# A graph network kernel: the shifted edge block stored with its slots innermost

## The edit

`xnegT` is a view of `xneg`'s memory in which word (f, k) lies at f * 30 + k. ScalarE writes slot k into it, 96 words at a distance of 30 words; before, it wrote 96 neighbouring words. The maximum reads the 30 slots of a feature as neighbouring words; before, they lay 96 words apart. The read of `xblk` by the shift and everything else stay. The path for nodes of more edges than two blocks hold, which this data does not need, keeps its layout.

```diff
@@ -158,6 +158,7 @@
         d32 = xneg[:, :, :].rearrange("p k f -> p (k f)")[:, 0:NU * J].bitcast(i32)
+        xnegT = xneg[:, :, :].rearrange("p k f -> p (k f)").rearrange("p (f k) -> p f k", k=K)
         xneg_row = xneg[:, :, :].rearrange("p k f -> p (k f)")
@@ -516,7 +517,7 @@
                 for k in range(q * step, min(K, (q + 1) * step)):
-                    last = nc.scalar.activation(xneg[:, k, :], xblk[r][:, k, :], ACT.Identity,
+                    last = nc.scalar.activation(xnegT[:, :, k], xblk[r][:, k, :], ACT.Identity,
                                                 bias=neg[:, r, k:k + 1])
@@ -1050,7 +1051,7 @@
             def block_max(n, r):
                 dve.wait_ge(neg_done, 2 * n + r + 1)
-                reduce(part[:, r, 1, :], xneg[:, :, :].rearrange("p k f -> p f k"), AX.X, ALU.max).then_inc(neg_used, 1)
+                reduce(part[:, r, 1, :], xnegT, AX.X, ALU.max).then_inc(neg_used, 1)
```

## What the kernel has to compute

```
h = relu(layernorm(x))
agg  = segment_sum(h[src], dst)                 # layer 0: rows gathered by source node
x = x + lstm_like(relu(agg @ W_rel + b_rel + h @ W_root))
h = relu(layernorm(x))
out1 = segment_sum(edge_attr, dst)              # 96 features per edge
out2 = segment_max(edge_attr, dst)              # 0 where a node has no edge
out3 = out1 / max(count, 1)
x = x + h + relu(concat(h, out1, out2, out3, u) @ W1 + b1) @ W2 + b2
```

## Baseline

| | |
|---|---|
| time, median of 3 runs | 2527.6 us (2527.49 to 2527.88) |
| the profiled execution: its time, its span | 2526.98 us, 2525.0 us |
| mean granted TensorE clock | 0.939 of full |
| busy: PE, DVE (VectorE) | 2040.6 us (81%), 2023.5 us (80%) |
| busy: ACT (ScalarE), POOL (GpSimd) | 1701.8 us (67%), 1671.3 us (66%) |
| maxima, `part<-xneg` | 98, 508.6 us |
| sums, `part<-xblk` | 98, 506.6 us |
| shifts, `xneg<-xblk,neg` | 2940, 812.5 us |

### One profiled run, no edit

The page is one execution under the profiler, slowest core; times in us unless marked ns, Lnnn a source line. Parts: engine busy times, 40 slices in busy tenths (PEclk is TensorE's granted clock), DMA queues, the critical chain, the costliest instruction groups (busy, mean ns, idle before and its releaser), DMA issues.

```text
span 2525.0 us, 59178 instructions
## 1 busy us (share of the span) xinstructions
PE 2040.6 (81%) x15756; PEld 1928.3 (76%) x15757; DVE 2023.5 (80%) x3115; ACT 1701.8 (67%) x5995; POOL 1671.3 (66%) x1741
## 2 busy tenths in 40 slices
PE   0035988988888888898898888988988988888887
PEld 0025878878878888788888888878878878888887
DVE  8937788888888888887887878888888888888883
ACT  3416777777777777767767767767767777777773
POOL 5767766766767766766666666666667766667720
PEclk9996999999999999999999999999989999999999
DMA  8757544544544444444444444444544544444420
GB/s 155 230 185 213 167 141 134 164 147 138 164 144 145 159 146 152 147 140 154 144 139 146 153 139 141 157 139 137 160 140 141 161 147 142 154 142 148 156 89 10
DMA packets 185620, 373.08 MB, mean 148 GB/s; under 512 B 87292, under 2 KB 120444, under 8 KB 175628
## 3 DMA queue, kind: packets, MB, share of 16 engines
q0 software_dynamic: 92512, 330.35, 41.7%
q1 hardware_dynamic: 85950, 35.58, 5.7%
q10 hardware_dynamic: 7120, 6.71, 0.8%
HBM read 389.48 MB, written 12.85 MB: 159 GB/s over the span
## 4 chain that ended last, share of the span: by engine, by line
DVE 37%; issue 35%; DVEq 15%; PE 8%; POOL 3%; ACT 2%; DMA 1%; POOLq 0%; ACTq 0%
DVE part L1061 10%; DVE xblk L1057 6%; DVEq L1041 4%; DVEq L248 3%; PE acc L675 3%; POOL rows L432 2%; DVEq L1032 2%; DVEq L1033 2%; DVE pv L1041 2%; PE pF L675 2%; PE pB L675 2%; PE pTA L675 1%; DVE lnb L886 1%; DVEq L1036 1%; DVE agg L1033 1%
## 5 line engine op out<-in xcount | busy, mean ns | idle before, releaser
L432 POOL DMA_INDIRECT rows<-hsplit,sidx x1568 | 1490.0, 950 | 679.1 <-issue 441.4
L519 ACT ACTIVATE xneg<-xblk,neg 128x96 f32<-128x96 f32 x2940 | 812.5, 369 | 219.8 <-DVE part L1053 145.7
L675 PE MATMUL acc<-rows,hot 128*128 128x256 f16 x3920 | 577.3, 314 | 322.0 <-DVE agg L1033 269.9
L675 PEld LDWEIGHTS acc<-rows,hot 128*128 x3920 | 489.6, 150 | 390.8 <-issue 340.5
L675 PE MATMUL pB<-h1T,Wih 128*128 128x128 f32 x4704 | 565.4, 280 | 2.8 <-ACT zT L597 2.1
L675 PEld LDWEIGHTS pB<-h1T,Wih 128*128 128x128 f32 x4704 | 554.5, 197 | 5.2 <-issue 3.9
L1053 DVE TENSOR_REDUCE part<-xneg 128x96 f32<-128x2880 f32 x98 | 508.6, 5190 | 35.7 <-ACT xneg L519 16.0
L1061 DVE TENSOR_REDUCE part<-xblk 128x96 f32<-128x2880 f32 x98 | 506.6, 5170 | 0.0
L532 ACT ACTIVATE xblk<-xblk,mask 128x96 f32<-128x96 f32 x1470 | 399.8, 361 | 0.0
L566 ACT ACTIVATE gio<-pB,gb 128x128 f32<-128x128 f32 x588 | 172.3, 364 | 299.3 <-PE pB L675 294.0
L675 PE MATMUL pB<-featT,W1e 96*128 96x128 f32 x2352 | 280.7, 276 | 0.1
(11 more groups left out here) (151 smaller groups left out, 1744.4 us busy)
## 6 DMA issues: line engine op xcount, KB each, us to landing
rows<-hsplit,sidx POOLq DMA_INDIRECT x1568
Wih<-in_x SPq DMA_DIRECT2D x7, 896.0 KB, 8.8
xa<-in_x SPq DMA_DIRECT2D x49, 128.0 KB
xf<-in_x SPq DMA_DIRECT2D x49, 128.0 KB
out<-ob SPq DMA_DIRECT2D x49, 128.0 KB
hsplit<-W ACTq DMA_DIRECT2D x4, 896.0 KB, 7.0
sidx<-in_src SPq DMA_DIRECT2D x196, 4.0 KB
Wih<-in_wih SPq DMA_DIRECT2D x3, 1024.0 KB, 6.3
```

The source lines that it names most:

```text
L432: pool.indirect_dma_start(rows[q % 2][:, j, :], None, hsplit, bass.IndirectOffsetOnAxis(ap=sidx[:, q, j:j + 1], axis=0)).then_inc(rows_in[ ...
L519: last = nc.scalar.activation(xneg[:, k, :], xblk[r][:, k, :], ACT.Identity, bias=neg[:, r, k:k + 1])
L675: return nc.tensor.matmul(o, l, r, start=a, stop=b)
```

## Timing with the edit

The kernel now needs 7.4% less time.

The changed kernel takes 2341.87 us (2339.33 to 2344.09, 4 runs) beside 2527.74 us (2527.49 to 2529.22, 4 runs) of the kernel before on the same chip: 186 us less, a ratio of 0.9263 (95% interval 0.9247 to 0.9279). The profiled execution took 2339.33 us, its span is 2337.5 us, and the granted clock is 0.98, where it was 0.939.

A forecast was written before the change was run, and what follows sets the result against it. The prediction took VectorE to set the pace, at about 47.8 us a tile, with GpSimd's gathers capping the gain; 2527.6 - 204 + 20 gave about 2344 us, range 2300 to 2430.

The forecast's parts named there:

- The price of a word: VectorE's maximum over 2880 words: 5190 ns, 1.80 ns a word, falls to 3.1 us, near the in-order multiply's 1.10 ns a word.
- a pause at each of the 96 outputs: Rival on VectorE's maximum: cost is per output word, it stays 5.2 us, kernel takes 2552 us; slower was given 0.10.
- The term was 204 us: VectorE's maxima: 2.1 us off each of 98, 4.2 us a tile, 204 us in all.
- The scattered store of ScalarE: ScalarE's 2940 shifts writing 120 bytes apart: 70 ns more each if so, its work a tile from about 35 to some 39 us.
- let most of the fill hide: ScalarE's block fill: 2.1 us longer, mostly hidden in the 2.7 us before the maximum at 1220.44.
- The cap by GpSimd: GpSimd's row and block gathers: 42.7 us of issues a tile cap the gain; 4.2 us a tile just fits.
- The give-back of 20 us: Gathers and fills that now arrive late: about 0.4 us a tile, 20 us, returned from the gain.

## Review

### Why the prediction was right, and where two of its terms missed

**The main cause.** The maximum over 2880 words a partition fell from 5190 to 3153 ns because it reads neighbouring words, and both maxima of a tile lay in the chain of waits, where each showed as a piece of about 4.1 us of "issue" that shrank to 1.3 and 2.1 us. Reading in order with the old store gave 2336.86 us; storing scattered with the old read gave 2532.96 us beside 2528.77 of the kernel before; the changed kernel takes 2341.87 us, 186 us less than before. So the gain comes from the read alone.

**The price of a word.** The prediction put the new maximum at 3.1 us, from the multiply over as many words in order, and rivalled it with a pause at each of the 96 outputs. It takes 3153 ns with the same 96 outputs, so there is no such pause. The term was 204 us (98 times its 2.1 us would be 206) and measured 199.6. What matters is whether the next word is near: 2 words apart (8 bytes) the maximum took 3153 ns, 4 words apart (16 bytes) 5381 ns, 96 words apart (384 bytes) 5190 ns. The Trainium skill, "SBUF — State Buffer", section "Specifications (TRN2)", gives SBUF 16-byte lines and says that at least two hits a line are needed for full bandwidth; the measured distances agree: two words of a line are read at 8 bytes apart, and one at 16 and at 384.

**The scattered store of ScalarE.** The prediction added 70 ns a shift and let ScalarE's work grow from 35 to 39 us a tile. This step missed: a shift's record is 101 ns longer (470 for 369), but 16 in a row take 4.46 us for 4.36, some 6 ns each. The busy time of all shifts rose by 30 us (812.5 to 842.6), and that of ScalarE as a whole by 6.9 us (1701.8 to 1708.7), so it still has 34.9 us a tile. The 70 ns were an assumption, and they stood in the rate, where the change is in the length of the record. Little hung on it: the prediction let most of the fill hide, and with the store scattered and the read as before the kernel took only 0.16% longer.

**The cap by GpSimd.** The prediction counted 42.7 us of issues a tile (its own terms make 42.6) and said that the gain just fits. That held: GpSimd's issues now take 32 x (0.956 + 0.30) + 2 x (1.008 + 0.30) = 42.8 us a tile, against a tile of 43.3 us (the 98 maxima, two a tile, start over 2098.3 us, which is 48.5 tiles). The tile of 47.8 us that the prediction read in the kernel before was one of its long ones; by the same count (2286.1 us) the mean was 47.1 us, so the room above the issues was 4.4 us. GpSimd's waits for TensorE fell from 227.9 to 33.1 us. With the sum read in order as well, VectorE lost another 213 us and the kernel only 9. With one gather of eight left out the changed kernel took 2312 us: GpSimd, or the traffic that it starts, holds back 30 us of the gain.

**The give-back of 20 us.** The prediction gave back 20 us for gathers and fills that arrive late, and nothing for anything else. This term was put together wrongly, though its net size is near: 200 - 186 = 14 us. Several larger pieces stand behind it. One was not foreseen: TensorE's clock. In 17 of the 42 tiles looked at, the stretch of 16 matmuls ahead of the dense stage ran at a granted clock of 0.50 to 0.54 (1.2 GHz all or nearly all the time) in 3.43 to 3.60 us, and VectorE's wait for the result behind it was 1.1 us longer than elsewhere; in the changed kernel the stretch takes 1.94 us at 1.00, and no tile waits longer. VectorE's waits there fell by 19.5 us in all. Against it, leaving out one row gather of eight made the changed kernel 30 us faster (26.1 us between the profiled executions), and the unchanged sums take 7.8 us more (5249 for 5170 ns each; why stays open). By VectorE's rows the account nearly closes: 199.6 + 19.5 - 7.8 - 26.1 = 185.2 us, beside 187.5 us between the two profiled spans. So the closeness of 2344 to 2341.87 us owes something to misses that cancel: that part of the match is luck.

**Which block gives what.** With block 0 alone in the new layout the kernel took 105 us less; the second block added 81 us. Each takes 100 us off VectorE. With block 0 alone the wait behind TensorE's stretch was already 17.3 of the 19.5 us shorter; with the second, GpSimd's waits for TensorE went from 126.8 to 33.1 us and VectorE's short instructions grew.

**What stays open.** How GpSimd's pace reaches VectorE. Between the changed kernel and the run with one gather of eight left out, 14.6 of 26.1 us are busy time of VectorE and 11.5 us idle time. The mask operation, a short instruction of VectorE over a block's 30 slots, alone makes 11.3 us of it: it takes 355 ns on the mean where it took 241, and 239 again with one gather fewer. All 46 masks of over 0.40 us start 0.47 to 0.59 us into an issue of GpSimd, and in half of the 46 the issue is longer too (1.02 to 1.04 us for 0.95). With the sum read in order as well, GpSimd was as busy and the mask took 255 ns, so a busy GpSimd is not enough for a long mask; where in the issue it falls counts. The Trainium skill, "GPSIMD: programming the Q7 cores", section "Limitations", says that GpSimd shares an SBUF port with VectorE; these rows agree with it and don't show it. Whether the idle time comes from rows that arrive late was not tried. What lowers TensorE's clock in those 17 tiles is open too: behind 2.56 us of idleness it once ran the same stretch at full pace.

### What to carry to other kernels

- Give a VectorE reduction 4-byte words that lie at most 8 bytes apart, and let the engine with slack do the scattered store: here the far read cost 65% more on 2880 words and the scattered store next to nothing (12 bytes apart was not tried). Judge a pipelined store by how long a row of instructions takes, not by the length of one.
- Ahead of taking time off the pacing engine, add up the issues of the next one per tile. Here that number (42.7 us) stood 4.4 us under the mean tile of 47.1 us, a saving of 4.1 us still arrived almost whole, and a second one of the same size brought 9 us in all.

### What the runs showed of the hardware

- Reading 2880 float32 words a partition in a reduction: 3153 ns at steps of 1 and 2 words, 5381 ns at 4 words, 5190 ns at 96. In order, the duration is steady (3152 to 3155 ns); at 96 words it varies (5029 to 5254 ns) and at 4 words too (5316 to 5444 ns).
- An activation of 96 words stored 120 bytes apart: 101 ns longer in its record, 6 ns longer in a row of them.
- TensorE's stretch of 16 matmuls: 3.47 us at a granted clock of 0.53 behind 2.03 us of idleness, 1.94 us at 1.00 behind 0.90 us; once 1.94 us also behind 2.56 us.
- In the changed kernel VectorE's 30-word mask operation takes 0.42 to 0.47 us for 0.23 when it starts 0.47 to 0.59 us into a gather issue of GpSimd of some 0.95 us, and 0.23 us when it starts within the first 0.40 us.
